# Taking the maximum of the attention scores over the partitions on TensorE instead of GpSimd, with a batch of compares moved

## The chip, the cores and the metric

The kernel runs on the 8 cores of one Trainium2 chip, one program for all of them. Nothing is exchanged between cores: each computes 256 of the 2048 output rows. Time is device microseconds of the slowest core. The profile records one execution; rows are of core 7, the slowest, unless another core is named.

## What is computed

A graph attention layer (16 heads of 32 columns, dense mask) and a feed-forward block follow each other, each behind a layer norm and with a residual. The part that matters here:

```python
seq = (x @ W_seq).reshape(N, H, DH)                     # N = 2048, H = 16, DH = 32
score1 = einsum('nhd,d->hn', seq, a1)
score2 = einsum('nhd,d->hn', seq, a2)
scores = leaky_relu(score1[:, :, None] + score2[:, None, :], 0.2)
scores = scores + (1.0 - adj)[None] * MASK_VAL
attn = softmax(scores, axis=-1)
hidden = einsum('hij,jhd->ihd', attn, seq).reshape(N, D_IN) @ W_out + b_out
```

The kernel needs no exponential for each pair of rows. With s1 the score of the own row and s2 that of the other row, exp(leaky_relu(s1 + s2)) is one of two products of a factor of s1 and a factor of s2, chosen by the sign of s1 + s2. So it needs, per head, the maximum of s2 over all 2048 rows (to keep the exponentials in range), exp(s2 - max) and exp(0.2 (s2 - max)) for every row, a compare s1 > -s2 for every pair, and products of a zero-or-one matrix with weighted values.

## The kernel before, in words

Every engine has its own list of instructions, written out by hand and run in order; semaphores tie the lists together. Rows stand on the 128 partitions in T = 16 tiles of 128 rows.

**First part.** Inputs arrive in a row on one DMA queue (SyncE): weights, the rows in four chunks, the first half of the mask (`adj_in[0]`), then, after the own scores were sent to memory and back as broadcast rows (`s1_rows`), the second half of the mask (`adj_in[1]`). TensorE computes squares and scores of the four chunks. VectorE turns them into `neg_s2` (minus s2, 128 partitions x 16 tiles x 16 heads); GpSimd computes the inverse root of the variances (L335).

**Value product, first half (seqA).** The loop at L436 runs t = 0 to 15. Each t is 12 matmuls of 256 columns (three products of half precision for each of four blocks; L365 to L367 are the lines of the helper). The result goes to PSUM bank t % 4, and t must wait until ScalarE has emptied that bank of tile t - 4 (`seqA_evac`, L656). Ahead of t = 8, TensorE sums the mask over the rows (L446, 16 matmuls), for which both halves of the mask must be made (`mask_made`; the second half is VectorE's L985).

**Value product, second half (seqB).** The same loop again into banks 4 to 7, L454. When its last product is done, SyncE loads two weight matrices of 1 MB each (L296, L297).

**ScalarE** goes through the t of both halves as well: it empties a bank (L656) and makes two compares (L675). After t = 5 it makes the exponentials (L709, L711, L713). They need VectorE's `e_d` (L988), which needs `smax_all`, the maximum over all partitions. Exponentials and the compare's sigmoid use different function tables, so a table is loaded before and after.

**GpSimd** makes `smax_all` with one instruction, `partition_all_reduce` (L339), between VectorE's reduction over the tiles (L980, L982, `smax_done`) and L988.

**VectorE** after its own compares of the first pair of heads and L982: the second half of the mask (L985), wait for `smax_all`, L988, L991, L993, 16 compares (`compare(0, 1)`), the scaling of `e_b` and `e_d` (L996, L997), the weighted values of pair 0 (L911), `lonely` (L1002: rows without a neighbour, for which seqB's t = 3 waits), the mask, then 16 compares of pair 1 and so on.

**Attention.** TensorE goes through the 8 pairs of heads; each pair is 192 products of 66 columns (L492, L496). Behind it come the output projection, the second layer norm and the feed-forward part, which is bound by TensorE.

Of the kernel before, what the change touches and what calls it, by code (L numbers as in the profile page):

```python
# [5 lines left out]
F32 = mybir.dt.float32  # L6
# [4 lines left out]
ALU = mybir.AluOpType  # L11
ACT = mybir.ActivationFunctionType
AX = mybir.AxisListType

CORES = 8
P = 128
N = 2048
D = 512
H = 16
# [32 lines left out]
def units(q, jb):  # L52

    order = [(TB * jb + j, hh) for j in range(TB) for hh in range(2)]
    n = DVE_UNITS[q][jb]
    picked = {i * 16 // n for i in range(n)} if n else set()
    return [u for i, u in enumerate(order) if i in picked], [u for i, u in enumerate(order) if i not in picked]


def gat_moe_kernel(nc, xT, x_own, adjT, w_seq, w_seqT, a_cols, w_out, attn_w, next_w, w1, w2, cols, rows, out):  # L60
    ctx = ExitStack()
    with ctx:
        def sb(name, shape, dt):
            return ctx.enter_context(nc.sbuf_tensor(name, shape, dt))

        def sem(name):
            return ctx.enter_context(nc.semaphore(name))
# [74 lines left out]
        ident = sb("ident", [P, P], F32)  # L142
        ones_mean = sb("ones_mean", [P, P], F32)
# [22 lines left out]
        neg_s2 = sb("neg_s2", [P, T, H], F32)  # L166
        big_s2 = sb("big_s2", [P, T, H], F32)
        smax = sb("smax", [P, H], F32)
        smax_all = sb("smax_all", [P, H], F32)
        e_b = sb("e_b", [P, T, H], F32)  # L170
        e_d = sb("e_d", [P, T, H], F32)
        c_own = sb("c_own", [P, A, H], F32)
# [10 lines left out]
        ps = ctx.enter_context(nc.psum_tensor("ps", [P, 8, 512], F32))  # L183
# [9 lines left out]
        def acc_bank(q, a):  # L193
# [10 lines left out]
        wsum_step, wmean_done, w_centred = sem("wsum_step"), sem("wmean_done"), sem("w_centred")  # L204
# [8 lines left out]
        s1_turned, s1T_evac, s1T_out = sem("s1_turned"), sem("s1T_evac"), sem("s1T_out")  # L213
        s1_rows_in = [sem(f"s1_rows_in{i}") for i in range(2)]
        mask_made, mask_summed, lonely_done, mask_ready = (sem(n) for n in ("mask_made", "mask_summed", "lonely_done",
                                                                           "mask_ready"))
        smax_done, smax_all_done = sem("smax_done"), sem("smax_all_done")
        coef_step, exp_done = sem("coef_step"), sem("exp_done")
        ones_set = sem("ones_set")
        act_cmp, dve_cmp, g_ready = sem("act_cmp"), sem("dve_cmp"), sem("g_ready")  # L220
# [90 lines left out]
        @block.gpsimd  # L311
        def _(pool):
            pool.memset(ident[:, :], 0.0).then_inc(consts_made, 1)
            pool.memset(blocks[:, :], 1.0).then_inc(blocks_made, 1)
            pool.memset(ones_mean[:, :], 1.0 / D).then_inc(consts_made, 1)
            pool.memset(ones_u8[:, :], int(POS1)).then_inc(consts_made, 1)
            pool.memset(minus_half[:, :], -0.5).then_inc(consts_made, 1)
            pool.memset(ones_row, 1.0).then_inc(consts_made, 1)
            pool.wait_ge(consts_made, 5)
            pool.affine_select(out=ident[:, :], in_=ident[:, :], compare_op=ALU.not_equal, fill=1.0, base=0,  # L320
                               pattern=[[-1, P]], channel_multiplier=1).then_inc(consts_made, 1)

            pool.wait_ge(blocks_made, 1)
            pool.affine_select(out=blocks[:, :], in_=blocks[:, :], compare_op=ALU.is_ge, fill=0.0, base=0,
                               pattern=[[-DH, P // DH]], channel_multiplier=1).then_inc(blocks_made, 1)
            pool.wait_ge(blocks_made, 2)
            pool.affine_select(out=blocks[:, :], in_=blocks[:, :], compare_op=ALU.is_ge, fill=0.0, base=DH - 1,
                               pattern=[[DH, P // DH]], channel_multiplier=-1).then_inc(blocks_made, 1)


            for i in range(NCH):
                tiles = slice(CH * i, CH * i + CH)
                pool.wait_ge(var_step, 4 * i + 4)
                pool.nop(nofuse=True)
                pool.tensor_tensor(ln_r[:, tiles], ln_v[:, tiles], minus_half[:, :], ALU.pow).then_inc(ln_root, 1)  # L335


            pool.wait_ge(smax_done, 1)
            pool.partition_all_reduce(smax_all[:, :], smax[:, :], P, bass.bass_isa.ReduceOp.max)\  # L339
                .then_inc(smax_all_done, 1)  # L340


            for k in range(K):
                pool.wait_ge(wattn_hi_done, k + 1)
                pool.tensor_scalar(wattn_g[:, k], wattn_f[:, k], g_scaled[:, k:k + 1], 1.0, ALU.mult, ALU.mult)\
                    .then_inc(wattn_step, 1)
                pool.wait_ge(wattn_step, k + 1)
                pool.tensor_tensor(wattn_lo[:, k], wattn_g[:, k], wattn_hi[:, k], ALU.subtract).then_inc(wattn_lo_done, 1)


            for u in range(A):
                pool.wait_ge(norm_var, 2 * u + 2)
                pool.nop(nofuse=True)
                pool.tensor_tensor(ln_r[:, 2 * u:2 * u + 2], ln_v[:, 2 * u:2 * u + 2], minus_half[:, 0:2], ALU.pow)\
                    .then_inc(norm_root, 1)
                pool.wait_ge(norm_root, u + 1)
                pool.nop(nofuse=True)
                pool.tensor_scalar(norm_shift[:, u:u + 1], mv[:, u, 0:1], ln_r[:, 2 * u:2 * u + 1], -1.0,
                                   ALU.mult, ALU.mult).then_inc(shift_made, 1)

        @block.tensor
        def _(pe):
# [69 lines left out]
            scores(3)  # L432


            pe.wait_ge(wseq_lo_done, 1)
            for t in range(T):  # L436
                if t < 4:
                    pe.wait_ge(square_step, CH * (t + 1))
                else:
                    pe.wait_ge(seqA_evac, t - 3)  # L440
                if t == T // 2:

                    pe.wait_ge(mask_made, JB)
                    pe.wait_ge(s_evac, NCH)
                    for j in range(T):
                        last = pe.matmul(ps[:, 7, 0:OWN], ones_u8[:, :].bitcast(F8), mask_f8[:, j, :],  # L446
                                         start=(j == 0), stop=(j == T - 1))
                    last.then_inc(mask_summed, 1)
                product(ps[:, t % 4, 0:HW], t, wA_hi, wA_lo, seqA_done)
# [187 lines left out]
        def _(act):  # L637
# [65 lines left out]
            for t in range(T):  # L703
                values_out(t, 0)
                compare(2)
                if t == 5:

                    act.wait_ge(coef_step, 3)
                    act.activation(e_b[:, :, :], e_d[:, :, :], ACT.Exp).then_inc(exp_done, 1)  # L709
                    act.wait_ge(exp_done, 1)  # L710
                    act.activation(e_d[:, :, :], e_d[:, :, :], ACT.Exp, scale=0.2).then_inc(exp_done, 1)  # L711
                    act.wait_ge(coef_step, 4)
                    act.activation(c_own[:, :, :], c_own[:, :, :], ACT.Exp).then_inc(exp_done, 1)  # L713
            for t in range(T):
                values_out(t, 1)
# [98 lines left out]
        def _(dve):  # L814
# [63 lines left out]
            def compare(q, jb):  # L878

                mine = units(q, jb)[0]  # L880
                for i, (j, hh) in enumerate(mine):
                    h = 2 * q + hh
                    if i == 0 and jb == 0 and q in (0, 4):
                        dve.wait_ge(s1_rows_in[q // 4], 16)
                    inst = dve.tensor_scalar(g_u8[:, h, j, :], s1_rows[:, h, :], neg_s2[:, j, h:h + 1], POS1,  # L885
                                             ALU.is_gt, ALU.mult)
                    if i == len(mine) - 1:
                        inst.then_inc(dve_cmp, 1)
# [88 lines left out]


            dve.wait_ge(thr_done, NCH)
            dve.tensor_reduce(smax[:, :], neg_s2[:, :, :].rearrange("p t h -> p h t"), AX.X, ALU.min).then_inc(coef_step, 1)  # L980
            dve.wait_ge(coef_step, 1)
            dve.tensor_scalar(smax[:, :], smax[:, :], -1.0, None, ALU.mult).then_inc(smax_done, 1)  # L982

            dve.wait_ge(adj_in[1], 16)
            dve.tensor_scalar(mask_u8[:, TB:T, :], adj_f[:, TB:T], NEG1, None, ALU.mult).then_inc(mask_made, 1)  # L985
            dve.wait_ge(smax_all_done, 1)
            top = smax_all[:, :].unsqueeze(1)
            dve.scalar_tensor_tensor(e_d[:, :, :], neg_s2[:, :, :], -1.0, top.to_broadcast([P, T, H]), ALU.mult,  # L988
                                     ALU.subtract).then_inc(coef_step, 1)
            dve.wait_ge(s1_turned, 1)  # L990
            dve.tensor_tensor(s1_own[:, :, :], s1_own[:, :, :], top.to_broadcast([P, A, H]), ALU.add).then_inc(coef_step, 1)  # L991
            dve.wait_ge(coef_step, 3)
            dve.tensor_scalar(c_own[:, :, :], s1_own[:, :, :], -0.8, 0.0, ALU.mult, ALU.min).then_inc(coef_step, 1)  # L993
            compare(0, 1)
            dve.wait_ge(exp_done, 2)
            dve.tensor_scalar(e_b[:, :, :], e_b[:, :, :], KAPPA, None, ALU.mult).then_inc(coef_step, 1)  # L996
            dve.tensor_scalar(e_d[:, :, :], e_d[:, :, :], -KAPPA, None, ALU.mult).then_inc(coef_step, 1)  # L997
            dve.wait_ge(coef_step, 6)
            weight_products(0, 0)

            dve.wait_ge(mask_summed, 1)
# [3 lines left out]
            dve.tensor_tensor(mask_u32, mask_u32, lonely[:, :].bitcast(U32).unsqueeze(1).to_broadcast([P, T, OWN // 4]),  # L1005
                              ALU.bitwise_or).then_inc(mask_ready, 1)
            weights_low(0, 0)
            compare(1, 0)
            compare(1, 1)
            weight_products(0, 1)  # L1010
            dve.wait_ge(mask_ready, 1)
# [254 lines left out]
```

## Time and profile before

| | us |
|---|---|
| median of 2 runs | 225.36 (224.45 and 226.28) |
| time of the profiled execution | 226.41 |
| its span on core 7, first to last instruction | 224.7 |
| spans of the eight cores | 215.2 to 224.7 |
| busy on core 7: TensorE, VectorE, ScalarE, GpSimd | 195.1, 167.6, 147.2, 21.1 |

The profiled execution is 1.7 us longer than the span of its slowest core, and 1.05 us longer than the median. Busy shares are means over stages that differ.

### The profile page before, as it was taken

What the parts mean: (1) busy time and instruction counts of PE and PEld (TensorE: products, weight loads), DVE (VectorE), ACT (ScalarE), POOL (GpSimd) and SP (SyncE); (2) the same over time, 40 slices, a digit from 0 to 9 for tenths busy, and PEclk for the clock granted to TensorE, in tenths of its full rate; (3) what the DMA queues carried; (4) which work ended last, traced back from release to release, by engine and by line L of the source; (5) the groups of instructions that cost most, each with busy time, mean ns of one, the idle gap of its engine ahead of it and who ended that gap; (6) DMA issues with size and microseconds to landing.
All of it is one profiled execution on the core that took longest, in us unless ns stands there. A gap on an engine that the chain in (4) does not pass through costs nothing.

```text
span 224.7 us, 6665 instructions; the slowest of 8 cores (215.2 to 224.7 us)
## 1 busy us (share of the span) xinstructions
PE 195.1 (87%) x2916; PEld 166.1 (74%) x2916; DVE 167.6 (75%) x299; ACT 147.2 (66%) x296; POOL 21.1 (9%) x30
## 2 busy tenths in 40 slices
PE   0278979893999998399999999789799999999993
PEld 0278959782788888399998898776345988888861
DVE  1376898915999999956999999756855789992062
ACT  3336377944999999999069999965445499540002
POOL 2000523200000000000000000084430000000000
PEclk9999999999799999759997999969969999999999
DMA  4999959920000002800000001992620078000002
GB/s 90 257 289 331 322 181 306 268 75 0 4 0 3 0 0 80 295 7 6 3 6 0 3 3 15 297 408 57 258 96 1 9 262 293 3 3 0 3 0 93
DMA packets 4525, 24.31 MB, mean 108 GB/s; under 512 B 768, under 2 KB 784, under 8 KB 2064
## 3 DMA queue, kind: packets, MB, share of 16 engines
q1 hardware_dynamic: 4496, 23.89, 32.8%
q8 instruction: 23, 0.38, 0.7%
q14 instruction: 6, 0.05, 0.1%
HBM read 23.35 MB, written 0.54 MB: 106 GB/s over the span
## 4 chain that ended last, share of the span: by engine, by line
PE 64%; DVE 12%; issue 8%; DMA 6%; ACT 4%; POOL 3%; SPq 1%; POOLq 0%; DVEq 0%
PE ps L492 16%; PE ps L365 12%; PE ps L367 12%; PE ps L366 12%; PE ps L496 8%; DMA region_b<-in_xT 6%; PE ps L479 2%; POOL ln_r L335 2%; DVE region_x L841 2%; DVE region_g L851 1%; DVE region_g L828 1%; DVE region_g L885 1%; PE ps L583 1%; ACT region_x L648 1%; PE ps L520 1%
## 5 line engine op out<-in xcount | busy, mean ns | idle before, releaser
L675 ACT ACTIVATE region_g<-region_b,big_s 128x256 fp8e4<-128x256 f32 x192 | 80.6, 501 | 1.2 <-DMA region_b<-s1T_dram 1.2
L492 PE MATMUL ps<-region_w,region_g 128*128 128x66 f16 x768 | 42.5, 203 | 6.6 <-issue 6.6
L492 PEld LDWEIGHTS ps<-region_w,region_g 128*128 128x128 fp8e4 x768 | 40.6, 104 | 9.9 <-issue 9.8
L496 PE MATMUL ps<-region_w,mask_u 128*128 128x66 f16 x384 | 40.5, 202 | 0.0
L365 PE MATMUL ps<-region_a,region_x 128*128 128x256 f16 x128 | 35.5, 278 | 4.3 <-ACT region_s L656 3.7
L365 PE MATMUL ps<-region_b,region_g 128*128 128x256 f16 (+1 forms) x144 | 36.0, 261 | 0.3 <-DVE region_b L1153 0.2
L366 PE MATMUL ps<-region_b,region_g 128*128 128x256 f16 (+1 forms) x144 | 36.0, 261 | 0.0
L367 PE MATMUL ps<-region_b,region_g 128*128 128x256 f16 (+1 forms) x144 | 36.0, 261 | 0.0
L367 PE MATMUL ps<-region_a,region_x 128*128 128x256 f16 x128 | 35.6, 278 | 0.0
L366 PE MATMUL ps<-region_a,region_x 128*128 128x256 f16 x128 | 35.6, 278 | 0.0
L496 PEld LDWEIGHTS ps<-region_w,mask_u 128*128 128x128 fp8e4 x384 | 26.6, 103 | 0.0
L1056 DVE SCALAR_TENSOR_TENSOR region_g<-region_s,region_g 128x2048 f16<-128x2048 f32 (+1 forms) x9 | 18.9, 2101 | 3.7 <-ACT region_g L732 3.7
L896 DVE TENSOR_TENSOR region_g<-region_g,mask_u 128x1024 uint32<-128x1024 uint32 x16 | 19.5, 1219 | 1.8 <-ACT region_g L675 1.8
L365 PEld LDWEIGHTS ps<-region_a,region_x 128*128 128x128 f16 x128 | 12.7, 100 | 6.9 <-ACT region_s L656 4.4
L885 DVE TENSOR_SCALAR region_g<-region_b,neg_s 128x256 uint8<-128x256 f32 x64 | 17.6, 346 | 0.0
L365 PEld LDWEIGHTS ps<-region_b,region_g 128*128 128x128 f16 x144 | 14.1, 98 | 2.2 <-issue 0.7
L732 ACT ACTIVATE region_g<-region_s 128x2048 f16<-128x2048 f32 (+1 forms) x9 | 15.6, 1732 | 0.0
L656 ACT ACTIVATE region_s<-ps,ln_r 128x256 f32<-128x256 f32 x32 | 15.2, 476 | 0.3
L367 PEld LDWEIGHTS ps<-region_b,region_g 128*128 128x128 f16 x144 | 14.1, 98 | 1.3
L366 PEld LDWEIGHTS ps<-region_b,region_g 128*128 128x128 f16 x144 | 14.1, 98 | 1.3
L811 ACT ACTIVATE region_g<-ps 128x512 f32<-128x512 f32 x2 | 1.2, 597 | 20.7 <-PE ps L367 20.7
L927 DVE TENSOR_TENSOR region_w<-region_b,region_w 128x2112 f16<-128x2112 f32 (+1 forms) x7 | 14.3, 2037 | 0.0
(167 smaller groups left out, 406.0 us busy)
## 6 DMA issues: line engine op xcount, KB each, us to landing
region_s<-in_w SPq DMA_DIRECT2D x8, 1024.0 KB, 6.7
region_b<-in_xT SPq DMA_DIRECT2D x3, 1024.0 KB, 15.6
region_g<-in_adjT SPq DMA_DIRECT2D x2, 1024.0 KB, 17.8
region_b<-s1T_dram SPq DMA_DIRECT2D x2, 1024.0 KB, 8.5
region_g<-in_w_seqT SPq DMA_DIRECT2D x4, 256.0 KB, 5.5
region_b<-in_xT SPq DMA_DIRECT2D x2, 512.0 KB, 9.3
region_g<-in_w_seq SPq DMA_DIRECT2D x1, 1024.0 KB, 20.2
region_x<-in_w_out SPq DMA_DIRECT2D x1, 1024.0 KB, 7.0
```

Source lines behind the costliest of these rows:

```text
L365: pe.matmul(outp, a_hi, b_hi, start=start, stop=False, **kw)
L366: pe.matmul(outp, a_hi, b_lo, start=False, stop=False, **kw)
L367: return pe.matmul(outp, a_lo, b_hi, start=False, stop=stop, **kw)
L492: pe.matmul(acc[:, hh * 2 * V1:(hh + 1) * 2 * V1], g_f8[:, 2 * q + hh, j, own], w[:, j, hh, part * 2 * V1:(part + 1) * 2 * V1], start=(fir ...
L496: last = pe.matmul(acc.rearrange("p (h k c) -> p h k c", k=2, c=V1)[:, :, 1, :], mask_f8[:, j, own], w[:, j, :, (2 * part + 1) * V1:(2 * p ...
L656: act.activation(seqv[:, t, 8 * half:8 * half + 8, 0:DH], ps[:, bank, 0:HW].rearrange("p (h c) -> p h c", c=DH), ACT.Copy, scale=ln_r[:, t ...
L675: inst = act.activation(g_f8[:, 2 * q + hh, j, :], s1_rows[:, 2 * q + hh, :], ACT.Sigmoid, bias=big_s2[:, j, 2 * q + hh:2 * q + hh + 1], s ...
L732: act.activation(wpart_hi[c][:, ks], w_stage[c % 4][:, ks], ACT.Copy, scale=WS).then_inc(whi_done, 1)
L885: inst = dve.tensor_scalar(g_u8[:, h, j, :], s1_rows[:, h, :], neg_s2[:, j, h:h + 1], POS1, ALU.is_gt, ALU.mult)
L896: dve.tensor_tensor(g, g, m, ALU.bitwise_and).then_inc(g_ready, 1)
L927: dve.tensor_tensor(w[:, :, :, 2 * V1:4 * V1], w_prod[:, js], w[:, :, :, 0:2 * V1], ALU.subtract)\
L1056: dve.scalar_tensor_tensor(wpart_lo[c][:, ks], w_stage[c % 4][:, ks], WS, wpart_hi[c][:, ks], ALU.mult, ALU.subtract).then_inc(wlo_done, 1)
```

## The change

TensorE turns `smax` (128 x 16) to 16 x 128 with an identity ahead of t = 5 of seqA. VectorE takes the minimum of that along the free axis (16 x 1; the sign stays that of `neg_s2`, so the old L982 goes), and multiplies the 16 x 16 identity by it and by -D. TensorE multiplies a 16 x 128 matrix of 1/D with this diagonal ahead of t = 6: every partition then has the 16 maxima. VectorE copies them out of PSUM. The GpSimd instruction is gone. The batch `compare(1, 0)` (8 instructions) goes from behind the low weights of pair 0 to ahead of its products. The counts that ScalarE waits for are changed, so that its first exponential waits for `e_d` alone, and no longer for the two short instructions after it.

```diff
@@ gpsimd
-            pool.wait_ge(smax_done, 1)
-            pool.partition_all_reduce(smax_all[:, :], smax[:, :], P, bass.bass_isa.ReduceOp.max)\
-                .then_inc(smax_all_done, 1)
@@ tensor
+            def turn_smax():
+                pe.wait_ge(smax_done, 1)
+                pe.wait_ge(s1T_evac, 1)
+                pe.transpose(ps[0:H, 7, 0:P], smax[:, :], ident[:, :]).then_inc(smax_turned, 1)
+            def spread_smax():
+                pe.wait_ge(smax_step, 2)
+                pe.matmul(ps[:, 6, 0:H], ones_mean[0:H, :], smax_diag[:, :], start=True, stop=True)\
+                    .then_inc(smax_spread, 1)
             pe.wait_ge(wseq_lo_done, 1)
             for t in range(T):
+                if t == 5:
+                    turn_smax()
+                if t == 6:
+                    spread_smax()
@@ scalar
-                    act.wait_ge(coef_step, 3)
+                    act.wait_ge(coef_step, 1)
                     act.activation(e_b[:, :, :], e_d[:, :, :], ACT.Exp).then_inc(exp_done, 1)
                     act.wait_ge(exp_done, 1)
                     act.activation(e_d[:, :, :], e_d[:, :, :], ACT.Exp, scale=0.2).then_inc(exp_done, 1)
-                    act.wait_ge(coef_step, 4)
+                    act.wait_ge(coef_step, 3)
@@ vector
-            dve.tensor_reduce(smax[:, :], neg_s2[:, :, :].rearrange("p t h -> p h t"), AX.X, ALU.min).then_inc(coef_step, 1)
-            dve.wait_ge(coef_step, 1)
-            dve.tensor_scalar(smax[:, :], smax[:, :], -1.0, None, ALU.mult).then_inc(smax_done, 1)
+            dve.tensor_reduce(smax[:, :], neg_s2[:, :, :].rearrange("p t h -> p h t"), AX.X, ALU.min).then_inc(smax_done, 1)
+            dve.wait_ge(smax_turned, 1)
+            dve.tensor_reduce(smax_col[:, :], ps[0:H, 7, 0:P], AX.X, ALU.min).then_inc(smax_step, 1)
+            dve.wait_ge(smax_step, 1)
+            dve.tensor_scalar(smax_diag[:, :], ident[0:H, 0:H], smax_col[:, 0:1], -float(D), ALU.mult, ALU.mult)\
+                .then_inc(smax_step, 1)
             dve.wait_ge(adj_in[1], 16)
             dve.tensor_scalar(mask_u8[:, TB:T, :], adj_f[:, TB:T], NEG1, None, ALU.mult).then_inc(mask_made, 1)
-            dve.wait_ge(smax_all_done, 1)
+            dve.wait_ge(smax_spread, 1)
+            dve.wait_ge(w_centred, 2)
+            dve.tensor_copy(smax_all[:, :], ps[:, 6, 0:H]).then_inc(smax_step, 1)
+            dve.wait_ge(smax_step, 3)
             top = smax_all[:, :].unsqueeze(1)
...
             dve.tensor_scalar(e_d[:, :, :], e_d[:, :, :], -KAPPA, None, ALU.mult).then_inc(coef_step, 1)
-            dve.wait_ge(coef_step, 6)
+            compare(1, 0)
+            dve.wait_ge(coef_step, 5)
             weight_products(0, 0)
...
             weights_low(0, 0)
-            compare(1, 0)
             compare(1, 1)
             weight_products(0, 1)
```

## Rows read from the trace of the kernel before

**Rows 1.** Spans and granted TensorE clock of cores 2, 3 and 7.

```profile
core 2: 222.7 us, clock 0.962
core 3: 219.1 us, clock 0.973
core 7: 224.7 us, clock 0.954
```

**Rows 2.** Chain that ended last: start us, us, what.

```profile
44.37 0.18 DVE smax L982
44.55 8.18 issue
52.73 0.40 POOL smax_all L339
53.16 0.43 DVE e_d L988
53.72 0.42 ACT e_b L709
```

**Rows 3.** Waits between 38 and 100 us: total us, times, longest.

```profile
DVE e_d L988 <- POOL smax_all L339: 7.5, 1, 7.5
```

**Rows 4.** TensorE in order of time, seqA: start us, us, instruction.

```profile
40.64 0.28 PE L365 MATMUL ps<-region_a,region_x 128*128 128x256 f16 x1 [0.60 <-DVE region_g L851]
...
47.20 1.91 PE L446 MATMUL ps<-mask_u,ones_u 128*128 128x256 fp8e4 x16
48.95 0.27 PE L365 MATMUL ps<-region_a,region_x 128*128 128x256 f16 x1
...
55.12 0.28 PE L365 MATMUL ps<-region_a,region_x 128*128 128x256 f16 x1 [3.39 <-ACT region_s L656]
...
59.33 0.27 PE L365 MATMUL ps<-region_a,region_x 128*128 128x256 f16 x1
```

**Rows 5.** TensorE instructions of single precision, by line: ns min/median/max.

```profile
L425 PE MATMUL ps<-ident,s_own x2: 273/273/273, 27.8 to 27.9; 128*16 128x128 f32 x2
```

```profile
L381 PE MATMUL ps<-region_g,ones_mean x8: 392/401/401, 13.1 to 14.6; 128*128 128x32 f32 x8
```

**Rows 6.** VectorE in order of time, 43 to 54 us.

```profile
43.74 0.59 DVE L980 TENSOR_REDUCE smax<-neg_s 128x16 f32<-128x256 f32 x1
...
44.45 1.22 DVE L985 TENSOR_SCALAR mask_u<-region_g 128x2048 uint8<-128x2048 f32 x1
...
53.81 4.28 DVE L885 TENSOR_SCALAR region_g<-region_b,neg_s 128x256 uint8<-128x256 f32 x16
```

**Rows 7.** ScalarE in order of time, 54 to 58 us.

```profile
54.61 0.46 ACT L656 ACTIVATE region_s<-ps,ln_r 128x256 f32<-128x256 f32 x1
55.08 1.28 ACT L675 ACT_TABLE_LOAD   x1
56.38 0.91 ACT L675 ACTIVATE region_g<-region_b,big_s 128x256 fp8e4<-128x256 f32 x2
```

**Rows 8.** Stretches of core 7: length, busy (count) by engine, clock, DMA.

```profile
53.00:58.00 5.00, 2.59 (x14) 1.66 (x15) 4.81 (x19) 4.22 (x10) 0.12 (x1) 0.76 0.01 2
...
86.00:100.00 14.00, 9.69 (x233) 9.60 (x233) 11.40 (x15) 13.96 (x37) 0.00 (x0) 0.76 0.45 153
```

**Rows 9.** Core 3 in order of time: its L985 and L446.

```profile
50.38 1.23 DVE L985 TENSOR_SCALAR mask_u<-region_g 128x2048 uint8<-128x2048 f32 x1 [4.50 <-DMA region_g<-in_adjT]
```

```profile
51.71 1.91 PE L446 MATMUL ps<-mask_u,ones_u 128*128 128x256 fp8e4 x16 [1.88 <-issue]
```

**Rows 10.** Chains from the end of seqB: two rows of core 6, then core 7.

```profile
85.30 0.61 issue
90.50 1.55 issue
```

```profile
86.02 0.61 issue
91.22 3.70 issue
```

More of the change, by code:

```diff
@@ L169, in gat_moe_kernel @@
         smax_all = sb("smax_all", [P, H], F32)
+        smax_col = sb("smax_col", [H, 1], F32)
+        smax_diag = sb("smax_diag", [H, H], F32)
         e_b = sb("e_b", [P, T, H], F32)
@@ L216, in gat_moe_kernel @@
                                                                            "mask_ready"))
-        smax_done, smax_all_done = sem("smax_done"), sem("smax_all_done")
+        smax_done, smax_turned, smax_step = sem("smax_done"), sem("smax_turned"), sem("smax_step")
+        smax_spread = sem("smax_spread")
         coef_step, exp_done = sem("coef_step"), sem("exp_done")
@@ L991, in _ @@
             dve.tensor_tensor(s1_own[:, :, :], s1_own[:, :, :], top.to_broadcast([P, A, H]), ALU.add).then_inc(coef_step, 1)
-            dve.wait_ge(coef_step, 3)
+            dve.wait_ge(coef_step, 2)
             dve.tensor_scalar(c_own[:, :, :], s1_own[:, :, :], -0.8, 0.0, ALU.mult, ALU.min).then_inc(coef_step, 1)
```

## The prediction

> **What bounds the kernel now.** I began with the spans of the cores, since the slowest one is the time: core 7 ends at 224.7 us, core 2 two microseconds earlier, core 3 at 219.1 [rows 1]. Then the chain that ended last: in core 7 it passes exactly through the place of the change. VectorE's smax is ready at 44.55, then 8.18 us pass in which nothing is shown, then GpSimd's record of 0.40 us, then e_d and the first exponential [rows 2]. The reader is to see that the short GpSimd record isn't the cost of that instruction; the empty 8.18 us ahead of it belong to it as well, because GpSimd has nothing else to wait for. The waits say who pays: VectorE sits 7.5 us before e_d [rows 3], and TensorE 3.39 us on a bank that ScalarE has not emptied [rows 4], since ScalarE stands at its exponentials. The times of TensorE give the rest. One t of seqA takes (47.20 - 40.64) / 5 = 1.31 us at the full 2.4 GHz (five products lie between the two rows), and the mask sum 48.95 - 47.20 = 1.75 us [rows 4]. TensorE stands still for 3.39 us until 55.12 (t = 10), and works afterwards at a lower granted clock: 0.76 on average from 53 to 58 [rows 8], which is the 1.2 GHz level for part of it. From t = 12, at 59.33 [rows 4], it is at full rate again, and stays busy until seqB ends at 86.02 [rows 10].
>
> **What that costs TensorE.** t = 5 begins at 40.64 + 2 x 1.31 = 43.26, t = 12 at 59.33: 16.07 us. The work in between is 7 x 1.31 + 1.75 = 10.92. So 5.15 us are lost: 3.39 of standing still, and the remaining 1.76 by the low clock and a short second wait for the next bank. This, not the 8.18 us, is what can be had.
>
> **The change, part by part.**
> *Removed:* GpSimd's instruction, 8.18 + 0.40 us behind smax, and L982 (0.18) ahead of it [rows 2].
> *Turn on TensorE.* smax now ends with L980, at 43.74 + 0.59 = 44.33 [rows 6]. TensorE would be at t = 5 at 43.26, so it stands 44.33 - 43.26 = 1.07 us. Behind that wait the whole of seqA is queued. The turn itself has the shape of L425, 273 ns [rows 5]; on the engine between 0.1 (as a matmul of half precision, 1.31 / 12) and 0.3 are lost. I take 0.25. A product of t = 5 begins at about 44.6.
> *VectorE's column and diagonal.* A reduction of 16 x 128 and a product of 16 x 16. Not shown before; the bounds are 0.18 (L982, rows 2) and 0.59 (L980, twice the elements, rows 6) for the first, and I take 0.4, and 0.18 for the second. They end near 44.7 + 0.4 + 0.2 = 45.3. TensorE is in t = 5 until 44.6 + 1.31 = 45.9, so they are hidden with 0.6 to spare; without that cover they would cost 0.6 to 1.0.
> *Spreading product:* a single-precision product of 16 columns; nearest is L381 with 32 columns, 0.40 [rows 5]; bounds 0.1 and 0.4 on the engine, I take 0.2. No wait.
> *New losses on TensorE:* 1.07 + 0.25 + 0.2 = 1.5 us (1.3 to 1.8; up to 2.8 with the cover gone). The 1.07 us is a third of the stop after which the clock was low, so no clock loss is counted.
> *VectorE afterwards.* Mask L985 from 45.3 for about 1.2 us, copy 0.2, e_d 0.43 [rows 2, 6]: e_d is ready near 47.1, against 53.16 + 0.43 now.
> *ScalarE.* It empties t = 5 at 46.0 to 46.4, makes two compares (0.8), loads the table (1.28 [rows 7]): 48.5. So e_d is there first. Three exponentials take about 1.0, the next bank is empty near 50.0, the way back to the sigmoid table 1.28 and two compares: t = 7 is emptied by 52.6. TensorE needs these banks at t = 10 and t = 11.
> *TensorE's way:* t = 5 from 44.6, spreading at 45.9, t = 6 from 46.1, mask sum at 48.8, t = 8 at 50.5, t = 10 at 53.1, t = 11 at 54.4, t = 12 at 55.8. No bank is late. 59.33 - 55.8 = 3.5 us; the same from the sum, 5.15 - 1.5 = 3.6. With the 1.3 to 1.8 above it is 3.3 to 3.9.
> *Compares moved and other waits.* compare(1, 0) is 8 compares, half of the 4.28 us that 16 take [rows 6]; the work is the same, only `lonely` comes some 2.1 us later than it would. VectorE is some 6 us earlier at e_d, so `lonely` is at about 56.5, and seqB needs it only at t = 3, about 55.8 + 7 x 1.31 = 65. Nothing. The changed counts on ScalarE are worth nothing while the table load covers them. No DMA and no queue of SyncE is moved past anything; but the load of the two weight matrices waits for the end of seqB and moves with it.
>
> *A rule against this change.* The whole wait that the trace puts ahead of and in the GpSimd reduction is 8.58 us for 128 x 16 numbers [rows 2]. The Trainium skill, page "GPSIMD Engine Reference", section 4.1 Engine selection, names GpSimd as the engine for reductions over partitions; by that rule the way over TensorE is no shorter, and the change buys nothing (rival D). The rows speak against it: what replaces the 8.58 us is two small products and three small VectorE instructions, none of them with a nearest row over 0.6 us.
> *A rule on the table loads.* In the trace the load takes 1.28 us and the compare after it begins 0.02 us later (55.08 + 1.28 = 56.36, next 56.38) [rows 7]. The Trainium skill, "ScalarE: Activation LUTs", section What ACT_TABLE_LOAD costs, has 1283 ns for the load and adds a drain of some 1380 ns for every switch. By the page the bank of t = 7 would be empty near 55.3, and TensorE would stand 0.9 us at t = 11, for a gain of 2.6; the sum above goes by the trace.
>
> **From there to the end.** Does the 3.5 us survive? From 59 to 86 TensorE is the bound (its records have no wait). In the attention part VectorE waits for TensorE's first pair, and ScalarE stands at TensorE's turned rows; both are driven by it, so they move along. Core 7: 224.7 - 3.5 = 221.2. Core 2 is taken to hold the same stop, and ends near 219.2. Core 3 is different: its second half of the mask lands at 50.38, and its mask sum stands waiting until 51.71 already now [rows 9]. It gains nothing and stays at 219.1 [rows 1]. It doesn't set the end, but limits what can be gained to 224.7 - 219.1 = 5.6.
>
> The profiled execution would thus go from 226.41 to 221.2 + 1.7 = 222.9. The median shown is 1.05 below the profiled time: 221.9.
>
> **Rivals.**
> *A. The mask takes the place of the maximum.* If the late mask falls on a core that is slow afterwards, the mask sum there starts at 51.7 instead of 48.8: 2.9 of the 3.5 us are gone. It decides from a landing of 48.8 - 1.2 = 47.6 on. For it: core 3, 50.38; against: core 7 has it by 44.45 [rows 6]. Time 221.9 + 2.9 = 224.8. Chance 0.17.
> *B. More is gained.* In the attention part of core 7 TensorE stands for another 3.70 us, core 6 only 1.55 [rows 10]; it begins 5.2 us behind the end of seqB in both, while the two matrices stream in (DMA share 0.45), and core 7's clock is 0.76 from 86 to 100 [rows 8]. Core 7 ends seqB 0.7 us after core 6. If a different order of the cores shortens this stop to 1.55, 2.15 and up to 1.5 of low clock are gained as well, and core 3 becomes the bound: 225.36 - 5.6 = 219.8. Chance 0.22.
> *C. Slower: the same stop grows.* The cores that are late now come closer together, and stream their matrices at one time; the stop in the attention part of the slowest core grows. It decides once the 3.70 us are over 7.2. The spread of 1.55 to 3.70 over a difference of 0.7 us shows that it is sensitive; against it stands that the stop has no sign of such a size in any core. 8 us would give 225.36 + 0.8 = 226.2. Chance 0.04.
> *D. It doesn't do what it says:* the way over TensorE is as long as the old one, or the 8.18 us belong to something that stays, and e_d stays near 53. Against: nothing else has a wait there, and the new instructions are short. TensorE would lose its 0.45 us of new work and keep its stops: 225.8. Chance 0.03. This is also what the rule of the Trainium skill, "GPSIMD Engine Reference", section 4.1, would make of it.
>
> **How the numbers follow.** Forecast 0.54, with 220.9 to 223.3: the bounds of the new instructions (-0.4, +0.3), and the two runs before that lie 1.8 apart. A 0.17, B 0.22, C 0.04, D 0.03. The range takes in most of A and B: 219.6 to 224.8; C, D and the ends of A and B are left out. Two per cent, about what a measurement of this kernel tells from no change, is 4.5 us: below 220.85 it counts as faster. That is B and a small part of the forecast's lower end, 0.25. Slower than 229.9 is a much worse C: 0.02. The rest, 0.73, is within 2%.
>
> **What would show it.** Right: the wait of VectorE for smax_all falls from 7.5 to under 1 us; e_d at 46.5 to 47.5; TensorE waits about 1.1 us ahead of the turn, not ahead of the spreading product, and has no stop at t = 10; granted clock 1.00 from 50 to 58; mask sum at 48.8; first exponential at 48.5, directly behind the table load; end of seqB near 82.5 in core 7, unchanged in core 3. Wrong: a stop at t = 6 (the cover is too thin), a stop at the mask sum in the slowest core (A), another length of the stop 5.2 us behind seqB (B, C), or a low clock after the 1.1 us.

## Result and profile after

| | before | after |
|---|---|---|
| median, us | 226.31 (10 runs) | 223.29 (11 runs) |
| ratio to before, 95% interval | | 0.9885 (0.9847 to 0.9922) |
| time of the profiled execution | 226.41 | 223.65 |
| its slowest core | 7, 224.7 | 1, 221.9 |

The medians take in executions in a second, slower state of the chip and the ratios do not, so kernels are compared by their ratios here. The change makes the kernel 1.2% faster, 2.6 us of 225.4 (1.8 to 3.4 by the interval); that is clear of noise, and less than the 2% from which the prediction counts a change as faster. Forecast were 3.5. A second measurement of the same kernel, on another occasion, gave 0.9875 (0.9827 to 0.9923), which is 2.8 us (1.7 to 3.9).

The spans, against [rows 1]. In two pairs of neighbouring cores a short one now stands beside a long one: 0 and 1, 6 and 7.

```profile
core 0: 213.2 us, clock 0.992
core 1: 221.9 us, clock 0.962
...
core 6: 213.3 us, clock 0.981
core 7: 221.3 us, clock 0.961
```

TensorE of core 1 in order of time, against [rows 4]: start, duration, instruction, and in brackets the idle time before it with what ended it. L437 is the turn, L442 the spreading product, L460 the mask sum.

```profile
40.34 0.28 PE L363 MATMUL ps<-region_a,region_x 128*128 128x256 f16 x1 [0.61 <-DVE region_g L865]
...
44.08 0.28 PE L437 MATMUL ps<-ident,smax 128*16 128x128 f32 x1 [0.95 <-DVE smax L994]
...
45.60 0.39 PE L442 MATMUL ps<-smax_diag,ones_mean 16*128 16x16 f32 x2
45.92 0.28 PE L363 MATMUL ps<-region_a,region_x 128*128 128x256 f16 x1
...
48.55 1.91 PE L460 MATMUL ps<-mask_u,ones_u 128*128 128x256 fp8e4 x16
50.30 0.27 PE L363 MATMUL ps<-region_a,region_x 128*128 128x256 f16 x1
```

The one wait that is left behind t = 3 is the 0.95 us ahead of the turn. It is counted from the end of the last product; from start to start the turn comes 1.11 us later than the next product would have (the last one starts at 42.86, and one follows another after 0.11). The turn itself costs 44.19 - 44.08 = 0.11 us, since the next product follows so soon. The spreading product costs 0.42: the last product ahead of it starts at 45.39, and the next behind it at 45.92 instead of 45.50. From 50.30 on no row of TensorE shows a wait, where 3.39 us stood before [rows 4].

VectorE in the same core, against [rows 6]: column (L996), diagonal (L998), mask, copy, e_d.

```profile
43.44 0.58 DVE L994 TENSOR_REDUCE smax<-neg_s 128x16 f32<-128x256 f32 x1
44.39 0.28 DVE L996 TENSOR_REDUCE smax_col<-ps 16x1 f32<-16x128 f32 x1 [0.37 <-PE ps L437]
44.71 0.22 DVE L998 TENSOR_SCALAR smax_diag<-ident,smax_col 16x16 f32<-16x16 f32 x1
46.49 1.23 DVE L1001 TENSOR_SCALAR mask_u<-region_g 128x2048 uint8<-128x2048 f32 x1 [1.56 <-DMA region_g<-in_adjT]
```

```profile
47.63 0.17 DVE L1004 COPY smax_all<-ps 128x16 f32<-128x16 f32 x1
47.83 0.42 DVE L1007 SCALAR_TENSOR_TENSOR e_d<-neg_s,smax_all 128x256 f32<-128x256 f32 x1
```

e_d is started at 47.83 instead of 53.16 [rows 2], and what it stands behind now is the arrival of the mask (1.56 us), not the maximum. ScalarE, against [rows 2, 7]: table, first exponential, table back.

```profile
47.09 1.28 ACT L723 ACT_TABLE_LOAD   x1
48.38 0.42 ACT L723 ACTIVATE e_b<-e_d 128x256 f32<-128x256 f32 x1
...
49.75 1.28 ACT L689 ACT_TABLE_LOAD   x1
51.04 0.91 ACT L689 ACTIVATE region_g<-region_b,big_s 128x256 fp8e4<-128x256 f32 x2
```

The exponential starts 0.01 us behind the end of the load (47.09 + 1.28 = 48.37): e_d, ready at 48.25, came in time, with 0.1 us to spare. The stretches of core 1, against [rows 8]: the first is at full clock with a busy TensorE (0.76 before), the second as low as before.

```profile
53.00:58.00 5.00, 5.00 (x48) 4.47 (x47) 5.00 (x14) 5.00 (x15) 0.00 (x0) 1.00 0.01 3
86.00:100.00 14.00, 9.28 (x222) 9.16 (x219) 8.97 (x11) 14.00 (x37) 0.00 (x0) 0.76 0.36 113
```

The chain behind the end of seqB, against [rows 10]: core 1, and then core 0, its neighbour.

```profile
81.90 0.61 issue
87.01 4.72 issue
```

```profile
81.33 0.61 issue
86.44 2.25 issue
```

seqB ends at 81.90 in the slowest core, before at 86.02: 4.12 us sooner (0.3 of it lies ahead of the change: t = 3 starts at 40.34, before at 40.64). The rest of the core, from there to its end, takes 221.9 - 81.9 = 140.0, before 224.7 - 86.0 = 138.7. The stop 5.1 us behind seqB is 4.72 us, where core 7 had 3.70. In this pair of cores about a third of what the change wins is given back; whether the change does that was the question for the experiments.

The eight cores together look different. This is the time from t = 3 to the end of seqB in each, in us:

| core | 0 | 1 | 2 | 3 | 4 | 5 | 6 | 7 | mean |
|---|---|---|---|---|---|---|---|---|---|
| before | 44.3 | 42.6 | 45.2 | 43.1 | 44.6 | 44.3 | 43.0 | 45.4 | 44.1 |
| after | 41.6 | 41.6 | 41.6 | 41.6 | 41.6 | 41.6 | 41.6 | 41.6 | 41.6 |

Core 7 saves 3.8 us, the mean core 2.5 and core 1 only 1.0: in the kernel before, the reduction on GpSimd starts 5.8 us (core 1) to 8.7 us (core 2) behind its input. From the end of seqB to the end of the core the eight take 134.8 us in the mean before and 135.3 after, and 134.1 in a second profile of the changed kernel.

### The profile page after: what moved, and what is told of

It reads as the page before. It is cut to its first block, busy times and chain, and to the rows that moved or that the text cites. A ratio compares the mean times of both kernels' runs of the same rounds, so it can differ in the third digit from the quotient of the medians.

```text
span 221.9 us, 6670 instructions; the slowest of 8 cores (213.1 to 221.9 us)
## 1 busy us (share of the span) xinstructions
PE 194.9 (88%) x2919; PEld 166.9 (75%) x2919; DVE 168.1 (76%) x301; ACT 148.1 (67%) x296; POOL 20.6 (9%) x29
## 4 chain that ended last, share of the span: by engine, by line
PE 69%; DVE 12%; DMA 6%; issue 5%; POOL 3%; ACT 2%; SPq 1%; POOLq 0%; DVEq 0%
PE ps L506 16%; PE ps L363 13%; PE ps L364 13%; PE ps L365 13%; PE ps L510 8%; DMA region_b<-in_xT 6%; POOL ln_r L338 2%; PE ps L493 2%; DVE region_x L855 2%; DVE region_g L865 2%; DVE region_g L842 1%; DVE region_g L899 1%; PE ps L597 1%; ACT region_x L662 1%; PE ps L534 1%
## 5 line engine op out<-in xcount | busy, mean ns | idle before, releaser
L510 PE MATMUL ps<-region_w,mask_u 128*128 128x66 f16 x384 | 41.0, 203 | 7.3 <-issue 7.3
L506 PE MATMUL ps<-region_w,region_g 128*128 128x66 f16 x768 | 42.6, 203 | 1.0 <-issue 1.0
L363 PE MATMUL ps<-region_a,region_x 128*128 128x256 f16 x128 | 34.9, 273 | 0.6 <-DVE region_g L865 0.6
L364 PE MATMUL ps<-region_a,region_x 128*128 128x256 f16 x128 | 34.9, 273 | 0.0
L365 PE MATMUL ps<-region_a,region_x 128*128 128x256 f16 x128 | 34.9, 273 | 0.0
L1075 DVE SCALAR_TENSOR_TENSOR region_g<-region_s,region_g 128x2048 f16<-128x2048 f32 (+1 forms) x9 | 18.4, 2049 | 2.5 <-ACT region_g L746 2.5
L363 PE MATMUL ps<-region_x 128*128 128x128 f16 x64 | 13.2, 243 | 2.4 <-DVE region_x L855 2.4
```

The source lines that it names most:

```text
L363: pe.matmul(outp, a_hi, b_hi, start=start, stop=False, **kw)
L364: pe.matmul(outp, a_hi, b_lo, start=False, stop=False, **kw)
L365: return pe.matmul(outp, a_lo, b_hi, start=False, stop=stop, **kw)
L506: pe.matmul(acc[:, hh * 2 * V1:(hh + 1) * 2 * V1], g_f8[:, 2 * q + hh, j, own], w[:, j, hh, part * 2 * V1:(part + 1) * 2 * V1], start=(fir ...
L510: last = pe.matmul(acc.rearrange("p (h k c) -> p h k c", k=2, c=V1)[:, :, 1, :], mask_f8[:, j, own], w[:, j, :, (2 * part + 1) * V1:(2 * p ...
L1075: dve.scalar_tensor_tensor(wpart_lo[c][:, ks], w_stage[c % 4][:, ks], WS, wpart_hi[c][:, ks], ALU.mult, ALU.subtract).then_inc(wlo_done, 1)
```

## Experiments

All ratios are to the kernel before, run on the same chip, with 95% intervals.

**1 and 2. The two parts of the change alone.** `moved_only` is the kernel before with the compares moved:

```diff
+            compare(1, 0)
             dve.wait_ge(coef_step, 6)
             weight_products(0, 0)
...
             weights_low(0, 0)
-            compare(1, 0)
```

> The kernel before with nothing changed but the 8 compares of compare(1, 0), which go ahead of the products of pair 0. Theory (the gain is all the maximum's): no difference, ratio 1.000 within 0.4%; the stop at t = 10 of seqA stays over 2 us in the slowest core. Rival (the moved compares carry part of the gain, since VectorE reaches the later waits in another order): 0.994 or less.

Measured: 1.0011 (0.9961 to 1.006), 225.36 us. TensorE of core 0 shows the old stops:

```profile
54.02 0.28 PE L365 MATMUL ps<-region_a,region_x 128*128 128x256 f16 x1 [2.91 <-ACT region_s L656]
56.59 0.39 PE L365 MATMUL ps<-region_a,region_x 128*128 128x256 f16 x1 [0.90 <-ACT region_s L656]
```

`max_only` is the changed kernel with compare(1, 0) back behind `weights_low(0, 0)`.

> The changed kernel with compare(1, 0) back at its old place. Theory (the gain is all the maximum's): ratio to the kernel before 0.985 to 0.992, the same as the whole change. Rival (compares carry part): nearer to 1.0 by at least 0.4% than the whole change.

Measured: 0.9838 (0.9796 to 0.9879), 222.34 us. The gain is the maximum's; of the moved compares none can be measured, within the 0.5% that the interval of `moved_only` leaves. Whether they cost something (0.9838 against 0.9885 and 0.9875) can't be told: the intervals overlap.

**3. What the way over TensorE still costs.** `no_max`: the changed kernel without reductions, turn, diagonal, spreading product and copy; smax_all is set to a constant.

```diff
-                if t == 5:
-                    turn_smax()
-                if t == 6:
-                    spread_smax()
...
-            dve.wait_ge(smax_spread, 1)
-            dve.wait_ge(w_centred, 2)
-            dve.tensor_copy(smax_all[:, :], ps[:, 6, 0:H]).then_inc(smax_step, 1)
-            dve.wait_ge(smax_step, 3)
+            dve.memset(smax_all[:, :], 4.5).then_inc(smax_step, 1)
+            dve.wait_ge(smax_step, 1)
```

> The changed kernel without the maximum: smax_all is a constant, so the reductions, the turn, the diagonal and the spreading product are left out (this changes the result where the maximum enters). It gives what the way over TensorE still costs. Theory: TensorE's wait ahead of the turn (0.95 us) and the two products (0.4 us) are gone, seqB ends 1.4 to 1.6 us sooner than in the changed kernel, and the time is 0.5 to 1.5 us less. Rival (the whole cost of the maximum was in ScalarE's wait, which is gone already): seqB ends at the same time, ratio as of the changed kernel.

Measured: 0.9833 (0.98 to 0.9865), 220.76 us. TensorE of core 7, the slowest: t = 3, and the mask sum, without a wait before it.

```profile
41.10 0.28 PE L363 MATMUL ps<-region_a,region_x 128*128 128x256 f16 x1 [0.60 <-DVE region_g L861]
47.66 1.91 PE L456 MATMUL ps<-mask_u,ones_u 128*128 128x256 fp8e4 x16
```

From t = 3 to the mask sum it takes 6.56 us, in the changed kernel 48.55 - 40.34 = 8.21: 1.65 us lost in the new way, where the prediction had 1.5. From t = 3 to the end of seqB seven cores take 39.9 us instead of 41.6; in core 2 the late mask held the mask sum up by 1.21 us. So the theory stands for seqA. In the time, 0.5% less (0.9833 against 0.9885) is not told from nothing: the intervals overlap, and `max_only` had 0.9838.

**4. The turn one step later.** `turn_t6`:

```diff
-                if t == 5:
+                if t == 6:
                     turn_smax()
-                if t == 6:
+                if t == 7:
                     spread_smax()
```

> The changed kernel with the turn ahead of t = 6 and the spreading product ahead of t = 7. Theory: smax is ready when TensorE comes to t = 6, so the wait of 0.95 us ahead of the turn is gone, the cover behind it stays, and seqB ends 0.9 us sooner; time 0.2 to 0.9 us less than the changed kernel. Rival: the wait moves to the spreading product or the mask sum, and nothing is gained.

Measured: 0.9806 (0.974 to 0.9872), 221.86 us. Ahead of the turn there is no wait any more, and cores with the mask in time take 40.4 us from t = 3 to the end of seqB, 1.1 us less. But in four cores TensorE waits ahead of the mask sum instead, since the mask was late there: 0.66 us in core 1, 1.13 in core 3, 0.45 in core 5, the slowest, and 0.17 in core 6. So theory and rival both hold, in different cores. By the ratios 0.7 to 0.8% are gained, with intervals that overlap those of the changed kernel. It is added to another edit below (10), and shows a smaller gain of the same sign there.

**5 and 6. The stop behind seqB: later transfers.** At the end of seqB SyncE issues 2 MB of weights. `late_after` and `late_before` issue them a pair of heads later, in the changed kernel and in the one before:

```diff
             sp.wait_ge(seqB_done, T)
+            sp.wait_ge(acc_done, 1)
             sp.dma_start(wout_f, w_out).then_inc(wout_in, 16)
             sp.dma_start(wattn_f, attn_w).then_inc(wattn_in, 16)
```

> The changed kernel; SyncE issues the two 1 MB weight matrices (w_out, attn_w) only when the first pair of heads is done (acc_done 1), some 7.7 us later than at the end of seqB. Theory (the stop of TensorE 5.1 us behind the end of seqB is its instructions standing behind these transfers): the stop at that place falls from 1.6 to 5.0 us to under 0.5 us in every core; a stop of the same kind may come back up to 10 us later, while the matrices stream. Time 1 to 4 us less than the changed kernel if it comes back short, the same if it comes back in full. Rival (the stop is a wait for the weights or the masked compares of pair 0): it stays at 1.6 to 5.0 us in its place.

> The kernel before with the same late issue of the two weight matrices. Theory: the stop behind the end of seqB goes as in the other kernel, and the difference between this and the changed kernel with late matrices is the whole shift of seqB's end, 3.5 to 4 us (ratio 0.983), because what was lost of it was lost in that stop. Rival: the difference is 2.6 us (0.9885) as without the late issue, so the stop took nothing of the gain.

Measured: 0.9777 (0.9733 to 0.982), 220.86 us, and 0.9808 (0.9747 to 0.9869), 221.70 us. The chain of `late_after`, core 0:

```profile
81.79 0.61 issue
94.94 2.50 issue
```

No core has a stop 5.1 us behind seqB; there is one of 1.1 to 3.6 us later, while the matrices stream. So the stop follows the transfers and isn't a wait for the weights or compares of the pairs. The expected 3.5 to 4 us between the two kernels did not come: 0.3% by the ratios, or 0.7 us, with intervals that overlap. The stop had only moved, and the comparison isn't cleaner than before. Why both kernels still gain 1 to 2% by the later issue stays open.

**7 and 8. The same 2 MB in four pieces.** `paced_after` and `paced_before`:

```diff
-            sp.dma_start(wout_f, w_out).then_inc(wout_in, 16)
-            sp.dma_start(wattn_f, attn_w).then_inc(wattn_in, 16)
+            for i, (dst, src, done) in enumerate(((wout_f, w_out, wout_in), (wattn_f, attn_w, wattn_in))):
+                for half in range(2):
+                    ks = slice(2 * half, 2 * half + 2)
+                    sp.wait_ge(acc_done, 2 * i + half + 1)
+                    sp.dma_start(dst[:, ks], src[:, ks]).then_inc(done, 16)
...
```

Two transfers now fill each matrix, so the waits for `wout_in` and `wattn_in` ask for 32 instead of 16.

> The changed kernel with the two 1 MB matrices as four transfers of 512 KB, one behind each of the first four pairs of heads. Theory (the stop of TensorE grows with what streams at one time in both cores of a pair): each transfer lasts 2 to 3 us, stops are single and under 1.5 us, the granted clock stays at 1.00 up to 110 us, the slowest core has 134 us or less from the start of the attention part to the end (139.4 in the changed kernel), time 217 to 220 us. Rival (any transfer that meets a fetch of instructions stops TensorE as long, whatever its size): up to four stops of 1.6 us or more, time as of the changed kernel or worse.

> The kernel before with the same four transfers. Theory: with the stops short in both kernels, the change is worth its whole shift of seqB's end, 3.5 to 4 us: this one 3.5 to 4 us slower than the changed kernel with the four transfers. Rival (late_before was only 0.8 us behind late_after): 1 us or less between them, so that something else behind seqB takes most of the shift.

Measured: 0.9739 (0.9687 to 0.9791), 218.75 us, and 0.9853 (0.9795 to 0.991), 222.03 us. The chain of `paced_after` in its slowest core, 7, and its stretch from 86 to 100:

```profile
94.76 0.31 issue
99.28 1.47 issue
```

```profile
86.00:100.00 14.00, 12.97 (x406) 12.75 (x402) 13.86 (x22) 14.00 (x37) 0.00 (x0) 1.00 0.27 79
```

The clock is 1.00 instead of 0.76, 12.97 us are busy instead of 9.28, and seven of the eight cores have no stop over 0.15 us up to 110 us beside the 0.61 at the start of the attention part. From the start of the attention part to the end this core takes 134.5 us (139.4 in the changed kernel's slowest). So the pieces bring some 1.4% in either kernel. The difference between the two kernels is 0.9853 - 0.9739 = 1.1%, or 2.6 us (an estimate from the two intervals: 0.8 to 4.3), the same as without the pieces and less than the 3.5 to 4 expected. (The medians lie 3.3 us apart, but kernels are compared by their ratios.) With the stops mostly gone the change is worth no more than with them: the theory that they took a part of its gain has no support here, and the intervals are too wide to rule it out.

**9. Once more, for the pairs of cores.** `after_again` is the changed kernel itself, measured again.

> The changed kernel once more, beside the two others of this set. Ratio 0.984 to 0.990 to the kernel before. In each pair of neighbouring cores (0 and 1, 2 and 3, 4 and 5, 6 and 7) the core that starts the attention part later has the longer stop 5 us behind it, 3.3 to 5.0 us against 1.5 to 2.3, if two cores that stream at one time are what lengthens it; if not, the longer stop falls on either.

Measured: 0.9875 (0.9827 to 0.9923), 221.93 us. Its slowest core, 2, has a stop of 3.21 us and takes 138.1 from seqB's end to its own: the 4.72 and 140.0 of the first profile did not come back. Seven profiled executions in which the matrices are issued at seqB's end (before, moved_only, pool_twice below, after, max_only, after_again, no_max) hold 28 pairs of neighbouring cores. In all 28 the core that starts its attention part later has the longer stop, and the less it is behind, the longer the stop is in the mean:

| lag within the pair, us | pairs | mean stop of the later core | mean stop of the earlier core | mean difference of the time from there to the end |
|---|---|---|---|---|
| under 0.8 | 11 | 4.2 | 1.7 | 5.6 |
| 0.8 to 1.6 | 7 | 3.6 | 1.9 | 4.2 |
| over 1.6 | 10 | 3.1 | 1.9 | 2.8 |

`turn_t6` is an eighth: in its four pairs too the later core, 1.3 to 1.4 us behind, has the longer stop (3.3 to 3.6 us against 1.6 to 2.4), but in one of them it took 1.1 us less from there to the end. With the maximum on GpSimd (12 pairs) the mean lag is 1.4 us and the later core's stop 3.6; over TensorE (12 pairs) 0.9 and 3.9.

**10. Both.** `paced_t6` is `paced_after` with the turn ahead of t = 6.

> The changed kernel with both: the turn ahead of t = 6 and the four transfers of 512 KB. Theory (the wait ahead of the turn and the stop behind seqB are separate losses): their gains add up, 0.3 to 0.9 us under the kernel with the four transfers alone (218.75 us), ratio 0.970 to 0.973. Rival (a lateness of the mask's second half takes the place of the wait at the turn): 0.974 or more, with TensorE waiting ahead of the mask sum in the slowest core.

Measured: 0.9701 (0.965 to 0.9751), 218.10 us: the fastest version, 3.0% under the kernel before. Over `paced_after` it is 0.4% by the ratios, as expected, but well inside the intervals. Core 2 had the rival's wait, 0.86 us ahead of the mask sum; it wasn't the slowest. Core 6 was, and its turn and the product after it stand in line without a wait:

```profile
44.91 0.27 PE L440 MATMUL ps<-ident,smax 128*16 128x128 f32 x1
...
46.42 0.39 PE L445 MATMUL ps<-smax_diag,ones_mean 16*128 16x16 f32 x2
...
48.07 1.91 PE L463 MATMUL ps<-mask_u,ones_u 128*128 128x256 fp8e4 x16
```

**11. What the 8.2 us were.** `pool_twice` is the kernel before with the GpSimd instruction twice:

```diff
+            pool.partition_all_reduce(smax_twice[:, :], smax[:, :], P, bass.bass_isa.ReduceOp.max)\
+                .then_inc(smax_again, 1)
+            pool.wait_ge(smax_again, 1)
             pool.partition_all_reduce(smax_all[:, :], smax[:, :], P, bass.bass_isa.ReduceOp.max)\
```

> The kernel before with GpSimd's partition_all_reduce run twice, one behind the other; the first result is thrown away. Theory (the empty 8.2 us ahead of its record are the instruction's own time): e_d comes some 8.3 us later than before, near 60, seqB's end 8 to 10 us later, time 233 to 236. Rival (the 8.2 us are a one-time start, as of a function loaded on first use, or a wait for something else): the second costs 0.5 to 2 us, e_d near 54, time 226 to 228.

Measured: 1.0068 (1.003 to 1.0105), 226.28 us. The theory fell. GpSimd of core 6, in order of time:

```profile
42.08 1.20 POOL L337 TENSOR_TENSOR ln_r<-ln_v,minus_half 128x4 f32<-128x4 f32 x1 [2.14 <-DVE ln_v L869]
50.70 0.39 POOL L341 PARTITION_ALL_REDUCE smax_twice<-smax  x1 [7.41 <-issue]
51.19 0.39 POOL L344 PARTITION_ALL_REDUCE smax_all<-smax  x1
```

The second begins 51.19 - 50.70 = 0.49 us after the first, in all eight cores. The reduction is cheap; the idle 7.41 us are paid before the first of the two.

**12. Paid once, or each time?** `paced_early_pool` is `paced_before` with a reduction near the start of GpSimd's list, ahead of the power instructions:

```diff
+            pool.wait_ge(consts_made, 6)
+            pool.partition_all_reduce(smax_early[:, :], ident[:, 0:H], P, bass.bass_isa.ReduceOp.max)\
+                .then_inc(early_done, 1)
             for i in range(NCH):
```

> The kernel before (maximum on GpSimd) with the four transfers of 512 KB, and one extra partition_all_reduce on 16 columns of the identity near the start of GpSimd's list (at about 3 us), its result thrown away. The run with two in a row showed that the second costs 0.49 us. Theory 1 (the 7 to 8 us are a start at the first use and last for the whole run): the one on smax is done within 1 us of smax, e_d is bound by the mask (44.5 to 48.5), TensorE has no stop at t = 10, seqB ends some 1.5 us sooner than with the way over TensorE; time 216.5 to 219 us, ratio 0.967 to 0.974. Theory 2 (the start is paid whenever the instruction follows the power instructions of L335): e_d at 50 to 53 as before, time as the kernel before with four transfers, ratio 0.985, or worse if the power instructions pay too.

Measured: 0.9863 (0.976 to 0.9967), 221.63 us: theory 2. GpSimd of core 7:

```profile
14.85 0.39 POOL L335 PARTITION_ALL_REDUCE smax_early<-ident  x1 [12.17 <-issue]
26.90 1.05 POOL L343 TENSOR_TENSOR ln_r<-ln_v,minus_half 128x4 f32<-128x4 f32 x1 [11.66 <-issue]
...
51.05 0.39 POOL L347 PARTITION_ALL_REDUCE smax_all<-smax  x1 [6.26 <-issue]
```

The early reduction itself starts 12.17 us behind the last instruction before it, with its input long made (9.8 to 14.0 us in the eight cores), and no power instruction has run by then. After the power instructions the reduction pays again: smax was ready at 46.72 and it starts at 51.05, 4.3 us later; in the other cores 5.2 to 7.4. The power instruction behind the early reduction is late as well: VectorE's variance was ready at 23.29, it starts at 26.90 and ends at 27.95, 4.7 us behind it; in the kernel before it started at once but took 2.95 us, and ended 3.1 us behind. In these runs the cost comes back whenever a reduction follows instructions of another kind. It is argued, not shown, that this is code being loaded.

## Why the prediction held, and which step missed

The measured median of 223.29 us lies 0.01 us inside the upper end of the forecast's range, 1.4 us over its value of 221.9. Some 0.9 of that is the smaller gain. The rest is the level of the set of runs, since 225.36 x 0.9885 would be 222.8. That the median still fell into the range is partly luck.

- **What bounds, and what can be had: right for core 7.** From t = 3 to the end of seqB the slowest core took 86.02 - 40.64 = 45.38 us [rows 4, 10] and takes 81.90 - 40.34 = 41.56 now: 3.82 sooner, forecast 3.3 to 3.9. `max_only` and `moved_only` show that it is the maximum's.
- **Terms of the new way: right in sum.** From start to start the wait costs 1.11 (1.07 said), the turn 0.11 (0.25), the spreading product 0.42 (0.2): 1.64, and `no_max` gives 1.65 for all, said were 1.5. Column and diagonal were hidden as said. No low clock followed the wait (1.00 from 53 to 58).
- **ScalarE and the table loads: right, with less to spare than said.** First exponential at 48.38, forecast 48.5. e_d was ready at 48.25 instead of 47.1, since the second half of the mask came at 46.49. The load takes 1.28 us and the next instruction follows within 0.02 us in both directions, and no bank is late at t = 11. The drain of 1.4 us in the Trainium skill, "ScalarE: Activation LUTs", section What ACT_TABLE_LOAD costs, isn't seen here. That the prediction worked out a gain of 2.6 us with that drain, and that 2.6 were measured, is chance.
- **The 8.18 us are the GpSimd instruction's: right in its effect, wrong in its nature.** They go when the instruction goes. But they are paid when a reduction follows another kind of instruction; a reduction behind a reduction takes 0.49 us. Had nothing stood between that needs another kind, the 0.49 us would be less than the 1.65 us that TensorE now loses; that is an estimate, no run tried it. The Trainium skill, "GPSIMD Engine Reference", section 4.1 Engine selection, names GpSimd for this reduction. For the time of this kernel that did not hold.
- **"Core 7: 224.7 - 3.5" and "core 2 is taken to hold the same stop": the step that missed, in size.** Measured are 2.6 and 2.8 us against 3.5; the first interval ends at 3.4, the second at 3.9, so the miss is at the edge of the noise. The prediction took what core 7 loses, 5.15 us, for the loss of whichever core is slowest, and core 7 lost the most of the eight. The mean core saved 2.5 us up to seqB's end (2.8 against `moved_only`, whose cores took 41.8 to 46.9 us), near to what was measured. Which core ends last changes between executions, so the gain of the whole is nearer to that of the cores together. This is argued from the table of the cores; no run holds it apart from noise.
- **"They move along" and rival C: not decided.** In the slowest cores of the first two profiles, before and after, the stop behind seqB grew from 3.70 to 4.72 us and the rest from 138.7 to 140.0, which would be rival C in a small size; the slowest core of `max_only` has 4.72 and 139.8 again. Against it: the second profile of the changed kernel has 3.21 and 138.1 in its slowest core, the mean rest of the eight cores is about the same (134.8 before, 135.3 and 134.1 after), and with the transfers in four pieces the change is worth 2.6 us as well.
- **The limit by core 3 and rival A did not come up in the slowest core.** In the profile after, all cores had the mask by 46.62, and core 3, which was to gain nothing, ended at 213.1. Which core has its mask late changes between executions; in `turn_t6` and `paced_t6` it delayed the mask sum by 0.17 to 1.13 us in five cores.

What stays open: that the stop is TensorE's own instructions waiting behind the matrices is argued, from its fixed place and from its following the transfers; no row shows it. That the neighbour lengthens it is a relation over 28 pairs; it wasn't tried with one core of a pair alone. That the way over GpSimd scatters the cores more at the start of the attention part (1.4 against 0.9 us of lag) rests on 12 pairs each and isn't clear of chance; that it scatters the time from t = 3 to the end of seqB is seen in the table of the cores. With the pieces, the slowest core is one with another stop further on, 2.45 us at 136.92 in `paced_after` and 3.68 at 134.36 in `paced_t6`, while other weights stream (DMA share 0.95 from 130 to 140 us there). No run spreads those transfers.

## What to carry to other kernels

A wait on a slow engine is worth what the bound engine loses by it (here 5.15 of 8.6 us), and that has to be read in every core, not in the slowest alone: the others lost less. The replacement should be laid where its operands are just ready: one step later TensorE no longer waited 0.95 us for it, though in some cores the mask then set the pace. Look at what streams beside the work, in this core and in its neighbour: the same 2 MB in four pieces brought as much again as the change (0.9739 against 0.9875). And measure a suspected instruction twice in a row before calling its time its own.

## What the runs showed of the hardware

- GpSimd: a `partition_all_reduce` of 128 x 16 costs 0.49 us behind another one, and starts 4.3 to 8.8 us after its input is ready when a `tensor_tensor` with power ran before it. The first one of a run, behind fills and selects, started 9.8 to 14.0 us behind them (`paced_early_pool`).
- Two neighbouring cores that each load 2 MB at nearly one time: the later one's TensorE stops 2.6 to 5.0 us, the earlier one's 1.2 to 2.3 (28 pairs). Behind the long stop of core 1 of the changed kernel, 4.72 us, the granted clock is low (0.76 from 86 to 100 us); in core 0, behind 2.25 us, it is 1.00 in that stretch.
- Pieces of 512 KB, some 7 us apart, caused no stop over 0.15 us up to 110 us in 22 of the 32 cores of four kernels; in the other ten the stops were 0.2 to 1.8 us.
